# Four graph layers on one core: the first chunk of edges scattered a layer earlier, counts stored in shorter runs, three orders changed

## The chip, the cores and the metric

The kernel runs on one core of one Trainium2 chip. The metric is the time of one execution on the device, in microseconds (us), the median of several. The engines are TensorE (PE, with PEld for its weight loads), VectorE (DVE), ScalarE (ACT), GpSimd (POOL) and SyncE (SP); each works through its own list of instructions, and they meet at semaphores. SP, ACT and POOL issue DMAs.

## The reference

A node matrix `x` (3125 x 64, fp32) goes through four layers. Each is x = x + layer(relu(layernorm(x))). 100,000 edges `src`, `dst` (sorted by `dst`) are shared, and `edge_attr_64` holds 64 values for each.

```python
# layer 0: attention over each edge's 4 heads
score = einsum('ehd,ehd->eh', Q[src], K[dst]) / 8
attn = softmax(score, axis=1)
h_new = segment_sum(V[src] * attn[:, :, None], dst)      # then @ Wo, + h, layernorm
# layer 1: two Chebyshev convolutions, each with two propagations
prop(h) = zeros.at[row].add(w[:, None] * h[col])         # w = -dinv[row]*dinv[col], no self loops
# layer 2: messages
message = relu(h[edge_index[1]] + edge_attr_64)
m = segment_sum(message, edge_index[0])                  # (1+eps)*h + m, then two dense layers
# layer 3: attention over the incoming edges of each node
out = segment_sum(alpha * z[src], dst)
```

## The kernel before, in words

Stages follow each other, each a block that all engines enter and leave together. `front` builds tables. `attend` (line 710) is layer 0. `spread` (line 1065) is layer 1 and the messages of layer 2, for which the edges have to lie in the order of `src`. `mlp` and `gat` are the rest.

**attend.** The loop runs over 100 items (a group of 1000 edges, as 8 tiles of 125, and a window of nodes), two a turn. For each, SP issues `spot`, `edges`, `rwin` and `dstrow` (lines 761 to 777). POOL gathers 8 tiles of source rows for the next item (line 805) once PE has weighed with the item before them (lines 996, 998). PE counts edges by node pair (line 1045) and VectorE adds that into the count matrix A (line 887, `add_counts`). VectorE multiplies scores (lines 873, 881), reads the next item's place (`place`, lines 841 to 849), then does the softmax over 4 heads (lines 911 to 923) and lays the weights into AO (line 925), on which PE weighs again. After the loop SP clears a row behind the sorted edges, issues the six loads of the first chunk of edges (`bring_half`, line 698, twice: features, node numbers, places), and only then the last `spot` and `edges`, for a gather whose rows are not used (item 100).

**spread, first phase.** A holds counts in bf16 as [128, 25 blocks, 3200]. ACT stores it in five pieces of 4,000 KB to `S.counts` in DRAM (`keep`, line 1424): two at the start, then at block rows 1, 4 and 7 of the turning. The turning makes A symmetric in its use: 84 `groups` of up to four pairs of blocks, transposed by PE (lines 1261, 1263) into three pairs of PSUM banks and copied back by VectorE (line 1567) and ACT (line 1432). PE waits for `kept[i // 5]` before a block row is overwritten. Ahead of it, PE transposes the sums of layer 0 (line 1248, 25 blocks) and VectorE adds them to T0 (line 1562), which SP loads. Then come diagonal, row sums (line 1281), the layer norm, dense parts, and four propagations of 625 matmuls (line 1331).

Beside all that, POOL scatters the edges into `S.sorted`, 40 chunks of 20 indirect DMAs (line 1229). SP waits for a half chunk's scatters, says so on `ready`, and brings the half after it (`both`, line 1180). SP does 23 chunks so, waits for the last propagation (line 1203), loads the counts back (`again`) beside 12 more, and does the rest.

**spread, second phase.** The edge loop runs over 40 items of four groups of six or seven blocks. PE gathers node rows by one-hot matmuls (line 1391), VectorE adds the features (line 1733), compares node numbers (`there`, line 1723), and splits relu(message) into three bf16 pieces, with ACT for the first two (lines 1537, 1539): remainder (line 1737), one-hot `lo` (line 1740), lowest piece (line 1743). PE then scatters them by matmul (line 1401) after waiting for `lo` and `low`. ACT loads sorted edges for an item once `ready` covers it.

Of the kernel before, what the change touches and what calls it, by code (L numbers as in the profile page):

```python
# [34 lines left out]
P = 128  # L35
N = 3125
D = 64
# [672 lines left out]
def attend(nc, I, S, sb, sem):  # L710
# [39 lines left out]
    with nc.Block() as block:  # L750

        @block.sync
        def _(sp):
            n = pairs_of(sp)

            def begin(i, s):
# [23 lines left out]
            sp.wait_ge(S.cleared, 16 * S.clears)  # L780
            r = sp.value_load(S.ovn[0:1, 2:3], min_val=0, max_val=E)
            sp.dma_start(S.sorted[bass.ds(r + OVB, P), :], S.zrow[0:ROW].unsqueeze(0).to_broadcast([P, ROW])).then_inc(S.tail, 16)
            sp.wait_ge(S.padded, 1)
            for hf in range(2):
                bring_half(nc, I, S, sp, 0, hf)
            g, b = begin(n * 2, 0)
            line(g, n * 2)

        @block.gpsimd
        def _(g):  # L790
# [21 lines left out]
            with g.Fori(0, n) as j:  # L812
                for s in range(2):
                    i = j * 2 + s
                    gather(i + 1, 1 - s, j * 16 + 16 + 16 * s)
            for t in range(T):
                g.wait_ge(got[0][t], n * 16 + 16)

        @block.vector
        def _(v):  # L820
# [31 lines left out]
            with v.Fori(0, pairs_of(v)) as j:  # L852
                for s in range(2):
# [64 lines left out]
                    v.tensor_tensor(S.hpw[:, bass.ds(before, W)], S.hpw[:, bass.ds(before, W)], S.ps[0:D, 3584:3584 + W],  # L918
                                    ALU.add).then_inc(q["proj_free"], 1)
# [6 lines left out]
                                    a4.unsqueeze(3).to_broadcast([TP, T, H, SUB]), ALU.mult).then_inc(q["ao"], 1)  # L926
                    assert own.n == STEPS + s, (own.n, s)
# [137 lines left out]
def spread(nc, I, S, sb, sem):  # L1065
# [72 lines left out]
    qr = {n: sem("r_" + n) for n in ("sc0", "sc1", "ready", "carrier", "acarrier")}  # L1138
# [10 lines left out]
    counts = S.A.rearrange("p (b k n) -> p b k n", b=NB, k=2)  # L1149
    AFTER = 23  # L1150
    TAKE = 2
# [12 lines left out]
    with nc.Block() as block:  # L1164

        @block.sync
        def _(sp):
# [11 lines left out]
            def both(c):  # L1179

                for hf in range(2):
                    sp.wait_ge(qr[f"sc{hf}"], c * (16 * HALF) + 16 * HALF)
                    sp.sem_inc(qr["ready"], 1)
                    bring_half(nc, I, S, sp, c + 1, hf)
# [5 lines left out]
            with sp.Fori(0, AFTER) as c:  # L1190
# [18 lines left out]
            for hf in range(2):  # L1209
                sp.wait_ge(qr[f"sc{hf}"], C2 * 16 * HALF)  # L1210
                sp.sem_inc(qr["ready"], 1)
# [6 lines left out]
        def _(g):  # L1218
# [4 lines left out]
            g.wait_ge(S.tail, 16)  # L1223
            with g.Fori(0, C2) as c:
                for hf in range(2):
                    g.wait_ge(S.landed[hf], c * 48 + 48)
                    g.sem_inc(qr["carrier"], 1)
                    for t in range(HALF):
                        g.indirect_dma_start(out=S.sorted, out_offset=bass.IndirectOffsetOnAxis(ap=to[:, hf, t:t + 1], axis=0),  # L1229
                                             in_=load[:, hf, t, :], in_offset=None).then_inc(qr[f"sc{hf}"], 16)  # L1230
# [12 lines left out]
        def _(pe):  # L1243

            for b in range(NB):
                if b % 8 == 0 and b >= 16:
                    pe.wait_ge(q["hpt_free"], b // 8 - 1)
                mm = pe.transpose(S.ps[:, 3072 + 512 * (b // 8 % 2) + D * (b % 8):3072 + 512 * (b // 8 % 2) + D * (b % 8) + D],
                                  S.hpT[:, b * P:(b + 1) * P], S.ident[0:D, 0:D])
                if b % 8 == 7 or b == NB - 1:  # L1250
                    mm.then_inc(q["hpt"], 1)
# [118 lines left out]
            with pe.Fori(0, pairs_of(pe)) as jj:  # L1370
                for s in range(2):
# [48 lines left out]
        def _(act):  # L1420
# [97 lines left out]
            def bring(i, s, g, b):  # L1518
# [3 lines left out]
                act.wait_ge(qr["ready"], g * 2 + 2)  # L1522
# [30 lines left out]
        def _(v):  # L1553
# [4 lines left out]
            v.wait_ge(q["h"], 16)  # L1558
            for n in range(4):
                v.wait_ge(q["hpt"], n + 1)  # L1560
                c = min(8, NB - 8 * n)
                v.tensor_tensor(T0[:, 8 * n:8 * n + c, :], T0[:, 8 * n:8 * n + c, :],
                                S.bank[6 + n % 2][:, 0:c * D].rearrange("p (b f) -> p b f", f=D), ALU.add).then_inc(q["hpt_free"], 1)
            v.wait_ge(q["hpt_free"], 4)
            for n, (i, j, c) in enumerate(groups):
                v.wait_ge(q["pair"], n + 1)
# [157 lines left out]

            begin(0, 0, 16)
            there(0, 0, 0)
            with v.Fori(0, pairs_of(v)) as jj:
                for s in range(2):
                    i = jj * 2 + s
                    for n in range(GN):  # L1730
# [3 lines left out]
                                        es[:, s, cols, 0:D], ALU.add).then_inc(qm["x"], 1)  # L1734
                        there(1 - k, n + 1, i * GN)
# [431 lines left out]
def build(nc, I, out):  # L2167
    with ExitStack() as ctx:
# [24 lines left out]
        S.landed = [nc.alloc_semaphore(f"landed{hf}") for hf in range(2)]  # L2193
        S.ps = ctx.enter_context(nc.psum_tensor("ps", [P, 4096], F32))
# [12 lines left out]
        S.counts = dram("counts", [NB, 2, P, NP // 2], BF16)  # L2207
# [53 lines left out]
```

## Time and profile before

| | us |
|---|---|
| median of 3 runs | 4082.64 |
| lowest, highest | 4072.29, 4088.93 |
| profiled execution | 4078.07 |
| its span, first to last instruction | 4076.3 |
| VectorE busy | 2238.4 (55%) |
| TensorE busy, weight loads | 1936.6 (48%), 1342.4 |
| GpSimd busy | 1592.5 (39%) |
| ScalarE busy | 1209.9 (30%) |
| mean granted TensorE clock | 0.697 of full |

Stages on the trace: front 0 to 207, attend to 1693, spread to about 3719, mlp to about 3860, gat to the end. Times in the rows are us from the span's start. A row of a timeline gives start, duration, engine, line, operation and count, and in brackets how long the engine was idle before it and what released it. A busy share of the whole span says little here, as stages have different limits.

### The profile page before, as it was taken

How to read it: one execution, taken by the hardware profiler on the slowest of the kernel's cores; microseconds unless marked ns; L12 is line 12 of the kernel's file. 1: busy time of each engine (PE TensorE's matmuls, PEld its weight loads, DVE VectorE, ACT ScalarE, POOL GpSimd, SP SyncE). 2: the span in 40 equal slices, each digit the busy share in tenths (PEclk: the TensorE clock that was granted, in tenths of full speed). 3: DMA queues.
4: the chain of work that ended last, by engine and by line, in shares of the span. 5: the costliest groups of instructions: out<-in, count | busy, mean ns of one | idle time of the engine just before them, and what ended most of it. 6: DMA issues, size and time to landing. Idle time of an engine off the chain costs nothing. (4 is left out here: it accounts for less than half of the span.)

```text
span 4076.3 us, 62411 instructions
## 1 busy us (share of the span) xinstructions
PE 1936.6 (48%) x16923; PEld 1342.4 (33%) x16923; DVE 2238.4 (55%) x4872; ACT 1209.9 (30%) x3818; POOL 1592.5 (39%) x1665
## 2 busy tenths in 40 slices
PE   5835544454444444330223249992211255655377
PEld 4623333333333333220111126661111245545222
DVE  6876766666676776430211013323211399997899
ACT  1154444444444444230001002100000133334744
POOL 0055555555555555456766640006667400000000
PEclk8966666666666666665555569995555598896599
DMA  8611111111111111542222210004443222221000
GB/s 277 249 42 40 40 40 40 40 40 40 40 40 40 40 40 40 172 124 55 59 52 53 52 34 1 0 11 138 136 115 102 61 75 83 74 82 42 0 0 8
DMA packets 399312, 266.91 MB, mean 65 GB/s; under 512 B 321473, under 2 KB 349310, under 8 KB 399090
## 3 DMA queue, kind: packets, MB, share of 16 engines
q1 hardware_dynamic: 306278, 87.81, 10.1%
q10 hardware_dynamic: 41488, 118.96, 8.1%
q0 software_dynamic: 51488, 59.40, 6.0%
q8 instruction: 34, 0.56, 0.1%
q14 instruction: 24, 0.19, 0.0%
HBM read 158.59 MB, written 107.47 MB: 65 GB/s over the span
## 5 line engine op out<-in xcount | busy, mean ns | idle before, releaser
L1229 POOL DMA_INDIRECT sorted_edges<-r_load,r_to x800 | 792.0, 990 | 736.3 <-DMA r_to<-places 439.6
L805 POOL DMA_INDIRECT hsrc<-h,edges x808 | 778.4, 963 | 693.5 <-PE ps L998 460.1
L873 DVE TENSOR_TENSOR prod<-ps,hsrc 125x1024 f32<-125x1024 f32 x200 | 245.0, 1225 | 323.3 <-remote 180.1
L996 PE MATMUL ps<-blank 128*64 128x160 bf16 x101 | 31.5, 312 | 590.2 <-remote 579.3
L1401 PE MATMUL ps<-R,w_work 128*128 128x64 bf16 x3000 | 145.1, 206 | 272.3 <-DVE R L1743 148.2
L1537 ACT ACTIVATE R<-w_work 128x384 bf16<-128x384 f32 (+1 forms) x160 | 85.8, 536 | 617.6 <-DVE w_work L1733 506.5
L1733 DVE TENSOR_TENSOR w_work<-ps,w_work 128x384 f32<-128x384 f32 (+1 forms) x160 | 91.2, 570 | 306.3 <-remote 296.6
L1391 PE MATMUL ps<-R 128*128 128x64 bf16 x3000 | 142.9, 208 | 225.5 <-issue 132.7
L1331 PE MATMUL ps<-R,A 128*128 128x192 bf16 x1250 | 183.0, 267 | 138.8 <-issue 136.0
L864 DVE TENSOR_SCALAR hot<-ramp,small 125x400 bf16<-125x400 int16 x800 | 219.6, 326 | 49.9 <-issue 47.7
L952 ACT ACTIVATE lo<-ramp,edges 125x128 bf16<-125x128 int16 x808 | 246.8, 387 | 0.0
L962 ACT ACTIVATE prod<-prod 125x64 f32<-125x64 f32 x800 | 194.1, 245 | 152.3 <-DVE prod L873 150.8
L1045 PE MATMUL ps<-hot,lo 125*128 125x400 bf16 (+2 forms) x1000 | 231.7, 400 | 0.0
L1401 PEld LDWEIGHTS ps<-R,w_work 128*128 128x128 bf16 x3000 | 121.4, 106 | 304.4 <-DVE w_work L1740 170.8
L996 PEld LDWEIGHTS ps<-blank 128*64 128x64 bf16 x101 | 12.8, 127 | 615.7 <-issue 615.7
L1391 PEld LDWEIGHTS ps<-R 128*128 128x128 bf16 x3000 | 118.9, 107 | 244.2 <-issue 133.6
L1641 DVE TENSOR_REDUCE c_red<-ps 128x64 f32<-128x192 f32 x100 | 35.7, 357 | 291.4 <-remote 162.8
L998 PE MATMUL ps<-AO,hsrc 125*64 125x64 f32 x1616 | 193.2, 314 | 0.0
L881 DVE TENSOR_REDUCE small<-prod 125x12 f32<-125x768 f32 x200 | 189.9, 949 | 3.4
L1331 PEld LDWEIGHTS ps<-R,A 128*128 x1250 | 124.3, 100 | 197.8 <-issue 162.2
L998 PEld LDWEIGHTS ps<-AO,hsrc 125*64 125x64 f32 x1616 | 184.5, 226 | 0.0
L1567 DVE CAST A<-ps 128x512 bf16<-128x512 f32 (+2 forms) x84 | 48.3, 628 | 233.1 <-DMA A<-in_src_dram 161.5
(414 smaller groups left out, 4419.4 us busy)
## 6 DMA issues: line engine op xcount, KB each, us to landing
w_work<-sorted_edges ACTq DMA_DIRECT2D x42, 1000.0 KB
sorted_edges<-A ACTq DMA_DIRECT2D x25, 1000.0 KB, 7.3
r_load<-in_edge_attr_dram SPq DMA_DIRECT2D x80, 312.5 KB
dstrow<-dst_rows SPq DMA_DIRECT2D x101, 234.4 KB
counts<-A ACTq DMA_DIRECT2D x5, 4000.0 KB, 30.2
A<-counts SPq DMA_DIRECT2D x12, 1600.0 KB
sorted_edges<-A ACTq DMA_DIRECT2D x3, 5000.0 KB, 28.7
hsrc<-h,edges POOLq DMA_INDIRECT x808
```

What stands on the lines that cost most here:

```text
L805: g.indirect_dma_start(out=hsrc[:, s, t, :], out_offset=None, in_=S.h0[:, :], in_offset=bass.IndirectOffsetOnAxis(ap=edges.bitcast(I32)[:, ...
L864: v.tensor_scalar(hot[0:TP, t, :], S.ramp[0:TP, OFF[t] * NB:OFF[t] * NB + SK], key[:, t:t + 1], None, ALU.is_equal).then_inc(q["hot"], 1)
L873: v.tensor_tensor(prod[0:TP, :].rearrange("p (t h f) -> p t h f", t=HT, h=H), S.ps[0:TP, hf * 1024:(hf + 1) * 1024].rearrange("p (t h f) - ...
L881: return own.did(v.tensor_reduce(score[:, hf * HT * H:(hf + 1) * HT * H - BYACT], prod[0:TP, 0:HT * H * D - BYACT * D].rearrange("p (c f) ...
L952: op = nc.scalar.activation(lo[0:TP, s, t, :], S.ramp[0:TP, 0:P], ACT.Square, bias=edges[0:TP, s, 3, t:t + 1])
L962: op = nc.scalar.activation(prod[0:TP, c * D:(c + 1) * D], prod[0:TP, c * D:(c + 1) * D], ACT.Copy, accum_out=score[:, hf * HT * H + c:hf ...
L998: mm = pe.matmul(sums.rearrange("d (h w) -> d h w", h=H)[:, :, OFF[t]:OFF[t] + SUB], hsrc[0:TP, s, t, :], AO[0:TP, t, :, :], start=False, ...
L1045: mm = pe.matmul(S.ps[:, at0 + c0:at0 + c1], lo[0:TP, s, t, :], hot[0:TP, t, c0 - k0:c1 - k0], start=False, stop=False, skip_group_check=True)
L1229: g.indirect_dma_start(out=S.sorted, out_offset=bass.IndirectOffsetOnAxis(ap=to[:, hf, t:t + 1], axis=0), in_=load[:, hf, t, :], in_offset ...
L1331: mm = pe.matmul(S.bank[m][:, 0:SP3 * D], S.A[:, bass.ds(i * (UN * P) + (j * NP + m * P), P)], part[:, j * SP3 * D:(j + 1) * SP3 * D], sta ...
L1391: mm = pe.matmul(S.bank[2 + k][:, b * D:(b + 1) * D], ohT[:, k, b * P:(b + 1) * P], hw[:, s1, d, :], start=(d == 0), stop=(d == SP3 - 1))
L1401: mm = pe.matmul(acc[:, GROUPS[n][0] + b, :], lo[:, k, b, :], mp[:, k, b, d, :], start=False, stop=False, skip_group_check=True)
```

## The change

1. *First chunk.* In `attend`, SP clears the row and issues the six loads of chunk 0 ahead of the item loop. POOL scatters chunk 0 behind its last gather, and SP then waits for these scatters and brings chunk 1. The loops of `spread` start at chunk 1. The semaphores of scattering and `ready` now live across the stages.
2. *Counts.* `S.counts` is [25, 5, 128, 640] for [25, 2, 128, 1600], in bf16: DRAM runs of 1,280 B for 3,200 B, for the stores and the loads.
3. *Sums.* Transposing the sums and adding them to T0 happens at group 42 of the turning's 84.
4. *Softmax.* In `attend`, VectorE takes maximum and difference right behind the sums, before `place`; exponent, reciprocal and AO follow, and adding the counts and the projected window come last.
5. *Lowest piece.* In the edge loop, line 1743's subtraction is done behind the next group's message. PE's scatter waits for one more.

```diff
@@ attend, sync
+            sp.wait_ge(S.cleared, 16 * S.clears)
+            r = sp.value_load(S.ovn[0:1, 2:3], min_val=0, max_val=E)
+            sp.dma_start(S.sorted[bass.ds(r + OVB, P), :], ...).then_inc(S.tail, 16)
...
+            sp.wait_ge(S.padded, 1)
+            for hf in range(2):
+                bring_half(nc, I, S, sp, 0, hf)
             with sp.Fori(0, n) as j:
...
             g, b = begin(n * 2, 0)
             line(g, n * 2)
+            for hf in range(2):
+                sp.wait_ge(S.sc[hf], 16 * HALF)
+                sp.sem_inc(S.ready, 1)
+                bring_half(nc, I, S, sp, 1, hf)
@@ attend, gpsimd, behind the gather loop
+            g.wait_ge(S.tail, 16)
+            for hf in range(2):
+                g.wait_ge(S.landed[hf], 48)
+                g.sem_inc(q["carrier"], 1)
+                for t in range(HALF):
+                    g.indirect_dma_start(out=S.sorted, ...).then_inc(S.sc[hf], 16)
@@ attend, vector
+                    own.settle(summed)
+                    v.wait_ge(q["summed"], 2 * i + 4)
+                    own.step(v.tensor_reduce(top, s4, AX.X, ALU.max))
+                    v.tensor_tensor(s4, s4, over(top, [TP, T, H]), ALU.subtract).then_inc(q["soft"], 1)
                     v.sem_inc(q["spot_free"], 1)
                     v.wait_ge(q["hot"], T * i + T)
                     v.sem_inc(q["edges_free"], 1)
                     place(own, i + 1, 1 - s, j * 16 + 16 + 16 * s)
-                    own.settle(summed)
-                    v.wait_ge(q["summed"], 2 * i + 4)
-                    topped = own.did(v.tensor_reduce(top, s4, AX.X, ALU.max))
-                    v.wait_ge(q["counted"], i + 1)
-                    add_counts(0)
-                    own.settle(topped)
-                    v.tensor_tensor(s4, s4, over(top, [TP, T, H]), ALU.subtract).then_inc(q["soft"], 1)
-                    add_counts(1)
-                    v.wait_ge(q["proj"], i + 2)
-                    v.tensor_tensor(S.hpw[:, bass.ds(before, W)], ...).then_inc(q["proj_free"], 1)
...
+                    v.wait_ge(q["counted"], i + 1)
+                    add_counts(0)
+                    add_counts(1)
+                    v.wait_ge(q["proj"], i + 2)
+                    v.tensor_tensor(S.hpw[:, bass.ds(before, W)], ...).then_inc(q["proj_free"], 1)
@@ spread
-    counts = S.A.rearrange("p (b k n) -> p b k n", b=NB, k=2)
+    counts = S.A.rearrange("p (b k n) -> p b k n", b=NB, k=5)
+    MIDDLE = len(groups) // 2
@@ spread, sync
-            with sp.Fori(0, AFTER) as c:
+            with sp.Fori(1, AFTER) as c:
                 both(c)
@@ spread, gpsimd
-            g.wait_ge(S.tail, 16)
-            with g.Fori(0, C2) as c:
+            with g.Fori(1, C2) as c:
@@ spread, tensor
             for n, (i, j, c) in enumerate(groups):
+                if n == MIDDLE:
+                    bring_sums()
...
-                        pe.wait_ge(qm["low"], i * GN + n + 1)
+                        pe.wait_ge(qm["low"], i * GN + n + 2)
@@ spread, scalar, ahead of the edge loop
+            act.sem_inc(qm["mid"], 1)
@@ spread, vector
             for n, (i, j, c) in enumerate(groups):
+                if n == MIDDLE:
+                    add_sums()
...
+            def lowest_of(n, ahead):
+
+                k, m = n % 2, size(n)
+                v.wait_ge(qm["mid"], ahead + 1)
+                v.tensor_tensor(mp[:, k, 0:m, 2, :], msg[:, k, 0:m, :], mp[:, k, 0:m, 1, :], ALU.subtract).then_inc(qm["low"], 1)
...
+                        lowest_of((n - 1) % GN, i * GN + n)
                         there(1 - k, n + 1, i * GN)
...
-                        v.wait_ge(qm["mid"], i * GN + n + 1)
-                        v.tensor_tensor(mp[:, k, 0:m, 2, :], msg[:, k, 0:m, :], mp[:, k, 0:m, 1, :], ALU.subtract).then_inc(qm["low"], 1)
...
+            lowest_of(GN - 1, pairs_of(v) * (2 * GN))
@@ main
-        S.counts = dram("counts", [NB, 2, P, NP // 2], BF16)
+        S.counts = dram("counts", [NB, 5, P, NP // 5], BF16)
```

## Rows read from the trace of the kernel before

**Rows 1.** The page: POOL and TensorE's clock in 40 slices, digits are tenths.

```profile
POOL 0055555555555555456766640006667400000000
PEclk8966666666666666665555569995555598896599
```

**Rows 2.** Waits, whole span: engine, line, what it waited for; us, times, longest.

```profile
POOL hsrc L805 <- PE ps L998: 460.1, 97, 7.1
```

**Rows 3.** Timeline of POOL, end of layer one: start, us, instruction [idle before <-releaser].

```profile
1600.06 1.11 POOL L805 DMA_INDIRECT hsrc<-h,edges  x1 [5.00 <-PE ps L998]
...
1658.63 1.10 POOL L805 DMA_INDIRECT hsrc<-h,edges  x1 [4.82 <-PE ps L998]
```

**Rows 4.** Timelines of DVE and PE, one item of layer one.

```profile
1591.76 0.69 DVE L925 TENSOR_TENSOR AO<-at,small 125x512 f32<-125x512 bf16 x1
...
1597.25 0.31 PE L996 MATMUL ps<-blank 128*64 128x160 bf16 x1 [6.31 <-remote]
```

**Rows 5.** Timeline of POOL: scatters after its two long waits.

```profile
1760.90 0.97 POOL L1229 DMA_INDIRECT sorted_edges<-r_load,r_to  x1 [40.80 <-DMA r_to<-places]
...
2759.74 0.97 POOL L1229 DMA_INDIRECT sorted_edges<-r_load,r_to  x1 [344.92 <-DMA r_to<-places]
```

**Rows 6.** Windows: us, busy (count) of PE, PEld, DVE, ACT, POOL, PEclk, DMA, GB/s.

```profile
1720.00:1765.00 45.00, 34.74 (x453) 28.40 (x451) 34.92 (x63) 31.51 (x63) 3.28 (x5) 0.86 0.88 313
1765.00:2000.00 235.00, 17.36 (x138) 13.01 (x138) 12.37 (x20) 10.40 (x20) 164.32 (x171) 0.50 0.24 53
2000.00:2415.00 415.00, 121.87 (x517) 59.05 (x517) 59.07 (x183) 31.33 (x126) 284.89 (x287) 0.56 0.24 53
2475.00:2600.00 125.00, 114.41 (x869) 82.85 (x870) 43.91 (x174) 27.91 (x113) 0.00 (x0) 0.97 0.00 1
3300.00:3400.00 100.00, 57.78 (x1253) 50.32 (x1254) 91.81 (x174) 30.74 (x58) 0.00 (x0) 0.89 0.23 75
```

**Rows 7.** Timelines of DVE (turning) and PE (propagation) while POOL scatters.

```profile
1819.89 0.69 DVE L1567 CAST A<-ps 128x512 bf16<-128x512 f32 x1 [21.71 <-issue]
...
2255.73 0.32 PE L1331 MATMUL ps<-R,A 128*128 128x192 bf16 x1 [1.08 <-issue]
```

**Rows 8.** Timelines of SP (issues) and DVE, end of layer one.

```profile
1656.85 0.50 SPq L702 DMA_DIRECT2D r_load<-in_edge_attr_dram  x1
...
1664.90 0.32 SPq L702 DMA_DIRECT2D r_load<-in_edge_attr_dram  x1
...
1668.35 2.71 SPq L707 DMA_DIRECT2D r_to<-places  x1
...
1693.32 0.42 SPq L1168 DMA_DIRECT2D w_work<-h  x1
...
1689.20 0.19 DVE L931 TENSOR_TENSOR R<-R,ps 64x40 f32 x1 [5.75 <-PE ps L1011]
```

**Rows 9.** Timelines of SP and POOL, start of layer one.

```profile
212.62 0.40 SPq L761 DMA_DIRECT2D spot<-items  x1
...
217.57 1.15 POOL L805 DMA_INDIRECT hsrc<-h,edges  x1 [0.17 <-issue]
...
234.61 0.94 POOL L805 DMA_INDIRECT hsrc<-h,edges  x1 [7.15 <-PE ps L998]
```

**Rows 10.** The page: DMA queue, kind: packets, MB, share of 16 engines.

```profile
q1 hardware_dynamic: 306278, 87.81, 10.1%
q10 hardware_dynamic: 41488, 118.96, 8.1%
```

**Rows 11.** Timelines of ACT's issues and of DVE, start of stage two.

```profile
1695.45 12.53 ACTq L1424 DMA_DIRECT2D counts<-A  x1
...
1725.39 6.36 ACTq L1424 DMA_DIRECT2D counts<-A  x1
...
1716.91 1.28 DVE L1562 TENSOR_TENSOR w_work<-w_work,ps 128x512 f32<-128x512 f32 x2 [23.28 <-DMA w_work<-h]
```

**Rows 12.** Groups by line: busy us, mean ns, idle before, its releasers.

```profile
L1737 DVE SCALAR_TENSOR_TENSOR w_work<-w_work,R 128x384 f32<-128x384 f32 (+1 forms) x160 | 92.0, 575 | 34.1 <-ACT R L1537 24.5 <-issue 0.2
```

More of the change, by code:

```diff
@@ L754, in _ @@
             n = pairs_of(sp)
+            sp.wait_ge(S.cleared, 16 * S.clears)
+            r = sp.value_load(S.ovn[0:1, 2:3], min_val=0, max_val=E)
+            sp.dma_start(S.sorted[bass.ds(r + OVB, P), :], S.zrow[0:ROW].unsqueeze(0).to_broadcast([P, ROW])).then_inc(S.tail, 16)
             def begin(i, s):
@@ L778, in _ @@
                     line(g, i)
[L780 to L785, printed above, removed]
             g, b = begin(n * 2, 0)
             line(g, n * 2)
+            for hf in range(2):
+                sp.wait_ge(S.sc[hf], 16 * HALF)
+                sp.sem_inc(S.ready, 1)
+                bring_half(nc, I, S, sp, 1, hf)
         @block.gpsimd
@@ L815, in _ @@
                     gather(i + 1, 1 - s, j * 16 + 16 + 16 * s)
+            g.wait_ge(S.tail, 16)
[3 more added lines that the diff above has]
+                for t in range(HALF):
+                    g.indirect_dma_start(out=S.sorted, out_offset=bass.IndirectOffsetOnAxis(ap=S.to[:, hf, t:t + 1], axis=0),
+                                         in_=S.load[:, hf, t, :], in_offset=None).then_inc(S.sc[hf], 16)
             for t in range(T):
@@ L926, in _ @@
                                     a4.unsqueeze(3).to_broadcast([TP, T, H, SUB]), ALU.mult).then_inc(q["ao"], 1)
+                    v.wait_ge(q["counted"], i + 1)
+                    add_counts(0)
+                    add_counts(1)
+                    v.wait_ge(q["proj"], i + 2)
+                    v.tensor_tensor(S.hpw[:, bass.ds(before, W)], S.hpw[:, bass.ds(before, W)], S.ps[0:D, 3584:3584 + W],
+                                    ALU.add).then_inc(q["proj_free"], 1)
                     assert own.n == STEPS + s, (own.n, s)
@@ L1137, in spread @@
     cl = {n: sem("k_" + n) for n in ("tp", "xt", "y", "t", "y1", "yfree", "hi", "r", "mid", "lo", "out", "wd", "carrier")}
-    qr = {n: sem("r_" + n) for n in ("sc0", "sc1", "ready", "carrier", "acarrier")}
+    qr = {n: sem("r_" + n) for n in ("carrier", "acarrier")}
     qm = {n: sem("m_" + n) for n in (
@@ L1181, in both @@
                 for hf in range(2):
-                    sp.wait_ge(qr[f"sc{hf}"], c * (16 * HALF) + 16 * HALF)
-                    sp.sem_inc(qr["ready"], 1)
+                    sp.wait_ge(S.sc[hf], c * (16 * HALF) + 16 * HALF)
+                    sp.sem_inc(S.ready, 1)
                     bring_half(nc, I, S, sp, c + 1, hf)
@@ L1209, in _ @@
             for hf in range(2):
-                sp.wait_ge(qr[f"sc{hf}"], C2 * 16 * HALF)
-                sp.sem_inc(qr["ready"], 1)
+                sp.wait_ge(S.sc[hf], C2 * 16 * HALF)
+                sp.sem_inc(S.ready, 1)
             with sp.Fori(0, rest_of(sp)) as k:
@@ L1229, in _ @@
                         g.indirect_dma_start(out=S.sorted, out_offset=bass.IndirectOffsetOnAxis(ap=to[:, hf, t:t + 1], axis=0),
-                                             in_=load[:, hf, t, :], in_offset=None).then_inc(qr[f"sc{hf}"], 16)
+                                             in_=load[:, hf, t, :], in_offset=None).then_inc(S.sc[hf], 16)
             g.wait_ge(qc["stored"], 48)
@@ L1243, in _, with bring_sums @@
         def _(pe):
[L1245 to L1251, printed above, removed]
-            pe.wait_ge(kept[0], 16)
+            pe.wait_ge(kept[0], 16)
+            def bring_sums():
+                for b in range(NB):
+                    if b % 8 == 0 and b >= 16:
+                        pe.wait_ge(q["hpt_free"], b // 8 - 1)
+                    mm = pe.transpose(S.ps[:, 3072 + 512 * (b // 8 % 2) + D * (b % 8):3072 + 512 * (b // 8 % 2) + D * (b % 8) + D],
+                                      S.hpT[:, b * P:(b + 1) * P], S.ident[0:D, 0:D])
+                    if b % 8 == 7 or b == NB - 1:
+                        mm.then_inc(q["hpt"], 1)
             for n, (i, j, c) in enumerate(groups):
+                if n == MIDDLE:
+                    bring_sums()
                 if j == 0 and i % 5 == 0:
@@ L1521, in bring @@
                 act.dma_start(hw[:, s, :, :], S.h3[bass.ds(b, P)]).then_inc(qm[f"hw{s}"], 16)
-                act.wait_ge(qr["ready"], g * 2 + 2)
+                act.wait_ge(S.ready, g * 2 + 2)
                 act.dma_start(es[:, s, :, :], S.sorted[bass.ds(g * SLOTS, SLOTS), :].rearrange("(p b) c -> p b c", p=P)).then_inc(qm[f"es{s}"], 16)
+            act.sem_inc(qm["mid"], 1)
             act.wait_ge(qm["const"], 1)
@@ L1557, in _, with add_sums @@
             own.step(v.tensor_scalar(offdiag, S.identb[:, :], -1.0, 1.0, ALU.mult, ALU.add))
[L1558 to L1564, printed above, removed]
+            def add_sums():
+                v.wait_ge(q["h"], 16)
+                for n in range(4):
+                    v.wait_ge(q["hpt"], n + 1)
+                    c = min(8, NB - 8 * n)
+                    v.tensor_tensor(T0[:, 8 * n:8 * n + c, :], T0[:, 8 * n:8 * n + c, :],
+                                    S.bank[6 + n % 2][:, 0:c * D].rearrange("p (b f) -> p b f", f=D), ALU.add).then_inc(q["hpt_free"], 1)
+                v.wait_ge(q["hpt_free"], 4)
             for n, (i, j, c) in enumerate(groups):
+                if n == MIDDLE:
+                    add_sums()
                 v.wait_ge(q["pair"], n + 1)
@@ L2193, in build @@
         S.landed = [nc.alloc_semaphore(f"landed{hf}") for hf in range(2)]
+        S.sc = [nc.alloc_semaphore(f"scattered{hf}") for hf in range(2)]
+        S.ready = nc.alloc_semaphore("ready")
         S.ps = ctx.enter_context(nc.psum_tensor("ps", [P, 4096], F32))
```

2 lines of the change are left out of this document (removed).

## The prediction

> **What bounds the kernel now.** The view in slices comes first [rows 1]: POOL works in two blocks, all through the first layer (about 207 to 1693 us) and again in two stretches of the second stage, and through nearly all of the second block TensorE's clock reads 5 tenths, its level of 1.2 GHz. The chain of waits of this profile covers only the last layer, so I read each stretch by its own waits.
>
> First layer: POOL's largest wait is for PE's line 998 [rows 2]. Its bursts of 8 gathers start every 14.64 us ((1658.63 - 1600.06) / 4, [rows 3]), of which it is idle 4.8 to 5.0. In that gap PE weighs the item: line 996 starts at 1597.25, but VectorE had ended AO (line 925) at 1592.45 [rows 4], 4.8 us sooner. PE had waited for data that POOL brings. So the loop gathers, weighs and gathers, and VectorE's softmax has 4.8 us to spare.
>
> Second stage: POOL scatters 40 chunks of edges with 20 instructions each. After chunk 0 it waits 40.8 us for places that SP loads behind the layer's other inputs, then runs from 1760.9 to 2414.8 (2759.74 - 344.92), 28.4 us for each of 23 chunks [rows 5]. It scatters the last 16 from 2759.74, after SP has waited for the propagations. What PE does beside it is the point. From 1720 to 1765, POOL idle, VectorE has 63 instructions, nearly all turning copies. From 1765 to 2000, POOL busy, it has 20 [rows 6]. One turning group then takes 22.4 us, 21.7 of it waiting, and a propagation step shows one matmul each 1.40 us, idle for 1.08 before each [rows 7]. In 1765 to 2415 PE is busy 139 of 650 us; in 2475 to 2600, POOL silent, 114 of 125. So scattering time is all but lost to PE: 139/650 = 0.21 against 0.92, a loss of at least 0.77 (more, since half of that busy time is at the low clock level, 1.2 GHz). Behind it the edge loop is VectorE's: 91.8 of 100 us busy [rows 6].
>
> **The change part by part.** The sum is made on the profiled execution, 4078.07 us (span 4076.3 and 1.8 around it); the median of the three runs is 4.6 us higher.
>
> (1) Chunk 0 inside the first layer, its start. SP issues the zero row and six loads ahead of the item loop. At the end of the layer the same six occupy SP from 1656.85 to 1671.06, 14.2 us [rows 8]. The first `spot` issue moves from 212.62 to about 227.5. Gather 0 (217.57) needs its edge row and moves to about 232.4; 8 gathers of 1.25 us end at 242.4, and gather 1, at 234.61 now [rows 9], starts then: +8 us. Bounds: 0 if issues on a quiet queue are all as short as the 0.40 us of that `spot` issue; +15 if nothing hides.
>
> (2) The same, at the layer's end. The issues that made gather 100 late vanish: it starts one period after 1658.63, at 1673.3, and ends at 1683.1. The 20 scatters follow it in POOL's order, at 1.27 us each (28.4 a chunk less its pauses), until 1708.5. SP then waits for their landing (about 2 us) and issues the second half of chunk 1 (6.2 us, 1664.90 to 1671.06), until 1717. From the layer's last work at 1689.20 to SP's first issue of the next stage at 1693.32 lie 4.1 us now, and that gives 1721: +27.5 us. Nothing covers it, since that last work is VectorE's and PE's own. The bounds are 22 and 33.
>
> (3) One chunk fewer in the second stage: 28.4 us less of POOL while PE crawls. At a loss of 0.77 that is -22 us; -28 if all is lost; 0 if PE's leftover is what ends the stretch anyway. Alone, parts 1 to 3 are a loss of 13 us: a chunk hidden nowhere replaces one that was four-fifths exposed.
>
> (4) Counts in runs of 1,280 B for 3,200 B. What is stored stays at 20.5 MB, in 16,000 runs for 6,400. Two queues give a price by size [rows 10]: q10's packets take 4076 x 0.081 x 16 / 41,488 = 127 ns for 2.87 KB, q1's 4076 x 0.101 x 16 / 306,278 = 21.5 ns for 287 B, so about 9.7 ns and 0.041 ns for each byte: 141 and 62 ns for the two runs, and the stores take 62 us for 56. More matters that ACT's issues block. Two stores go out in 2 us, the third's issue lasts from 1695.45 to 1708, and a later one until 1731.75 [rows 11], with ACT's copies behind it and PE behind those (three pairs of banks). If an issue returns when the runs before it are taken, 2.5 times as many make these waits end at about +23, +35 and +48 us after the stage's start, for +15, none and +38. On the other side the sums no longer stand ahead: now the first turning copy waits for T0 until 1716.91, +23.6 [rows 11]. At 0.59 us a group, about 20 to 50 groups instead of 64 are turned when POOL returns (at +67.6 now, sooner if SP's loads pass through the smaller packets). Each group left costs more in the crawl than a propagation step does: in 22.4 us a turning group does 0.59 us worth of work, while 16 matmuls at 1.40 do about 2.3 (at full speed 125 us for 869, 0.14 each). That is 1.7 us lost a group, 24 to 75 us for 14 to 44 groups; nothing if the turning still gets its 45 quiet us. I take +32, one third in from the lower end, since fit and direction are clear but the blocking is only inferred. So phase one is +10 with part 3, bounds -28 and +75 (+90 when the pauses of POOL, in which PE now does other work, go to turning as well).
>
> For the sum it isn't needed, but the Trainium skill, "DMA: Bandwidth & Descriptors", Specifications, puts line rate at 512 B and up, by which the runs would cost nothing, not 6 us. Its section "Queues, rings and completion order" has each engine take turns between queues packet by packet, by which smaller packets of ACT let SP's loads through sooner. No row here shows either, as no run of 1,280 B stands in this trace.
>
> (5) Sums in the middle: the same 25 transposes and four additions, 3 us, at group 42. In the crawl they would be 25 steps of 1.4, 35 us. That is in the bound above.
>
> (6) The reload of counts: 12 loads of 1.6 MB beside the edge loop, each 4.5 to 5 us by the fit; VectorE's idle time hides them. 0, within 5.
>
> (7) Softmax right behind the sums: subtraction and AO end about 1 us sooner, the next `place` about 0.4 us later. AO has 4.8 us to spare [rows 4], `place` feeds scores that PE takes 6 us before the next weighing. 0, but 0.1 us an item is 10 us: bounds -10 and +15.
>
> (8) Low pieces one group later. Line 1737 has 34.1 us of idle ahead of it, 24.5 of it for ACT [rows 12], and line 1743 now fills that. What is late next is PE: its scatter starts later by VectorE's next message, and PE isn't far off: busy 57.8 of 100 us at a mean clock of 0.89, it would need 57.8 x 0.89 x 2 = 103 of them at the low level throughout, and there its scatter and gather can't be done between two messages. -15 us, bounds -42 and +12.
>
> Sum: 8 + 27.5 + 10 + 0 - 15 = +30.5, so 4108.6 us by the profiled execution and 4113 by the median; I say 4110.
>
> **The rivals.** *B, the turning drowns*: parts 4 and 5 reach their upper bound, fewer than 30 groups done before POOL returns. +35.5 + 90 - 15 = +110: 4190 us. For it: [rows 7]. Against it: stores still move 313 GB/s in the quiet stretch [rows 6], so bytes and not runs may set their pace.
>
> *C, faster*: the issues are bound by bytes, so that the turning starts when the first store lands, some 7 us sooner than now, and ends before POOL returns. Then 20 groups leave the crawl (20 x 1.7 = -34), a chunk gives its 28 and the edge loop its full 34: 35.5 - 7 - 34 - 28 - 15 = -48 to -67: about 4030 us. It decides when at least 75 of the 84 groups are turned before POOL's first burst of the stage ends its wait. For it: ACT's first two stores were taken at once.
>
> *D, nothing to be measured*: part 4 neutral and the edge loop's gain 15 to 25: 35.5 - 22 - 15 = 0: 4080 us. "Doesn't do what it says" is here too: scattering in the first layer hides nothing.
>
> **How the numbers follow.** Forecast A (+12 to +70) 0.40, B 0.18, C 0.27, D 0.15. The range leaves out half of B and a little of C: 4030 to 4190. About 0.5% (20 us) can be told from no change. Faster is C: 0.27. Same is D and a quarter of A: 0.25. Slower is the rest of A and B: 0.48.
>
> **What would show it.** Right: second stage starts about 1729 on the trace; POOL ends its first phase near 2425 or sooner; waits of ACT's stores end at +23, +35, +48; more than 20 copies of the turning beyond POOL's return; VectorE without idle time ahead of line 1737 and an item of the edge loop at 13.2 us for 13.8. Wrong: a stage that starts before 1710, an attend period other than 14.6, a turning finished in the quiet stretch, or a PE that doesn't crawl when POOL's scatters meet fewer stores.

## The result and the profile after

The changed kernel takes 4138.66 us (median; 4126.58 to 4146.78) for 4079.19 us of the kernel before, measured beside it: a ratio of 1.0129, with a 95% interval of 1.0104 to 1.0154. That is 53 us slower (42 to 63). Forecast was 4110, slower, in a range of 4030 to 4190. The profiled execution has a span of 4132.0 us for 4076.3.

The page of the kernel after, POOL and TensorE's clock in the same 40 slices as [rows 1], and the queue that stores the counts as in [rows 10]:

```profile
POOL 0055555555555555546666720005666500000000
PEclk8966566666666666555555669996555598996599
...
q10 hardware_dynamic: 51088, 118.96, 8.1%
```

The picture is the same: two blocks of POOL in the second stage, and TensorE's clock at 5 tenths under them. The 9,600 further packets of q10 are the 16,000 runs in place of 6,400.

**First layer.** Timelines of SP and POOL at its start, of POOL, PE and VectorE at its end, and SP's first issue of the second stage (start, us, instruction, idle before and its releaser), to be held against [rows 8, 9]:

```profile
227.95 0.39 SPq L764 DMA_DIRECT2D spot<-items  x1
...
231.64 1.14 POOL L809 DMA_INDIRECT hsrc<-h,edges  x1 [14.30 <-issue]
...
243.90 0.94 POOL L809 DMA_INDIRECT hsrc<-h,edges  x1 [2.10 <-remote]
...
1695.36 1.00 POOL L825 DMA_INDIRECT sorted_edges<-r_load,r_to  x1 [0.30 <-issue]
...
1719.57 0.97 POOL L825 DMA_INDIRECT sorted_edges<-r_load,r_to  x1 [0.30 <-issue]
...
1725.34 1.04 PE L1021 MATMUL ps<-U,Mo 64*64 64x40 f32 x8 [31.51 <-ACT U L955]
...
1728.01 0.41 SPq L1179 DMA_DIRECT2D w_work<-h  x1
```

Gather 1 starts at 243.90 for 234.61, the 20 scatters occupy POOL from 1695.36 to 1720.5, and the second stage starts at 1728.01 for 1693.32. The line before the last one shows more than was asked: PE, whose last small work of the layer was done by 1689 before, stands for 31.5 us and goes on when the scatters have ended.

**Second stage, its quiet stretch.** ACT's issues of the stores, as in [rows 11]:

```profile
1728.03 24.21 ACTq L1438 DMA_DIRECT2D counts<-A  x3
...
1752.35 12.47 ACTq L1438 DMA_DIRECT2D counts<-A  x1
...
1767.07 10.88 ACTq L1438 DMA_DIRECT2D counts<-A  x1
```

They end 24.2, 36.8 and 49.9 us after the stage's start; +23, +35 and +48 were forecast. POOL's two returns after a long wait, as in [rows 5], and windows as in [rows 6] (us, then busy time and count of PE, PEld, VectorE, ACT and POOL, clock, DMA share, GB/s):

```profile
1795.16 0.97 POOL L1239 DMA_INDIRECT sorted_edges<-r_load,r_to  x1 [40.48 <-DMA r_to<-places]
...
2820.99 0.97 POOL L1239 DMA_INDIRECT sorted_edges<-r_load,r_to  x1 [401.38 <-DMA r_to<-places]
```

```profile
1755.00:1795.00 40.00, 20.68 (x246) 18.04 (x247) 18.90 (x35) 16.96 (x36) 0.00 (x0) 0.69 1.00 352
1795.00:2250.00 455.00, 43.52 (x386) 35.06 (x386) 34.79 (x63) 26.52 (x48) 314.55 (x326) 0.52 0.24 54
3350.00:3450.00 100.00, 52.31 (x1332) 47.68 (x1329) 94.17 (x179) 32.39 (x61) 0.00 (x0) 0.95 0.26 86
```

POOL is back 67.2 us after the stage's start, as before (67.6). In that time VectorE had begun its copies of 38 turning groups, for 59 before; the other 46 lasted until +483 us, and the diagonal follows at +490 (+318 before). Then POOL's wait for the propagations' end is 401.4 us for 344.9: work that PE had not done beside the scatters. From the stage's start to POOL's second return, which is called phase one from here on, it takes 1093.0 us for 1066.4.

**Edge loop.** VectorE is busy 94.2 of 100 us for 91.8, and the remainder's group, as in [rows 12]:

```profile
L1764 DVE SCALAR_TENSOR_TENSOR w_work<-w_work,R 128x384 f32<-128x384 f32 (+1 forms) x160 | 91.3, 570 | 18.7 <-ACT R L1552 17.9
```

An item beside no scatters takes 13.4 us (median between starts) for 13.8. The whole way from POOL's second return to the end of the program is shorter by 5.5 us only (1311.0 us for 1316.6): 4 items start beside the scatters for 6, so more of them come behind.

On the two profiled executions the difference is so made up: 34.7 us up to the second stage's start, 26.6 in phase one, -5.5 behind it, together 55.7.

### The profile page after: what moved, and what is told of

It is laid out like the page before. It is cut to its first block and busy times, and to the rows that moved or that the text cites. A ratio compares the mean times of both kernels' runs of the same rounds, so it can differ in the third digit from the quotient of the medians.

```text
span 4132.0 us, 62400 instructions
## 1 busy us (share of the span) xinstructions
PE 1887.2 (46%) x16923; PEld 1328.9 (32%) x16923; DVE 2256.7 (55%) x4873; ACT 1210.3 (29%) x3818; POOL 1628.4 (39%) x1665
## 5 line engine op out<-in xcount | busy, mean ns | idle before, releaser
L1239 POOL DMA_INDIRECT sorted_edges<-r_load,r_to x780 | 771.1, 989 | 778.7 <-DMA r_to<-places 495.8
L809 POOL DMA_INDIRECT hsrc<-h,edges x808 | 815.9, 1010 | 661.8 <-PE ps L1008 426.4
L1415 PE MATMUL ps<-R,w_work 128*128 128x64 bf16 x3000 | 129.5, 203 | 461.2 <-DVE R L1749 368.6
L1587 DVE CAST A<-ps 128x512 bf16<-128x512 f32 (+2 forms) x84 | 50.2, 631 | 424.7 <-DMA A<-in_src_dram 308.9
L1275 PE MATMUL ps<-identb,A 128*128 128x128 bf16 x300 | 41.7, 277 | 379.5 <-DVE A L1587 195.3
L1034 PE MATMUL ps<-rwin,there 120*125 120x256 bf16 x800 | 139.7, 331 | 153.8 <-DVE there L859 81.3
L955 ACT COPY U<-ps 64x160 f32<-64x160 f32 x101 | 28.9, 286 | 594.8 <-PEq L1012 594.8
L1446 ACT CAST A<-ps 128x512 bf16<-128x512 f32 (+2 forms) x84 | 43.1, 543 | 442.9 <-DMA A<-in_src_dram 319.3
```

What stands on the lines that cost most here:

```text
L809: g.indirect_dma_start(out=hsrc[:, s, t, :], out_offset=None, in_=S.h0[:, :], in_offset=bass.IndirectOffsetOnAxis(ap=edges.bitcast(I32)[:, ...
L1034: mm = pe.matmul(S.ps[0:TP, t * 256:(t + 1) * 256], there[:, t * TP:(t + 1) * TP], rwin[:, s, :], start=True, stop=True, skip_group_check= ...
L1415: mm = pe.matmul(acc[:, GROUPS[n][0] + b, :], lo[:, k, b, :], mp[:, k, b, d, :], start=False, stop=False, skip_group_check=True)
```

## The experiments

Five kernels hold one part of the change each, on top of the kernel before.

**The chunk alone.**

```diff
@@ attend and spread: the edits of change 1, nothing else
+            for hf in range(2):
+                bring_half(nc, I, S, sp, 0, hf)
             with sp.Fori(0, n) as j:
...
-            with sp.Fori(0, AFTER) as c:
+            with sp.Fori(1, AFTER) as c:
```

> Part 1 of the change alone: the first chunk brought and scattered inside the first layer; the rest as in the kernel before. Theory (a chunk hidden nowhere): the first layer ends 31 to 35 us later (9 at its start, 22 to 27 behind its last gather) and POOL's first phase is 28 us shorter, of which 0.77 to 1 comes back: +5 to +13 us in all. Rival (the whole loss of the change is here): +40 us or more, with the turning no longer done before POOL returns. Rival (the scatters are absorbed): 0 or below, with the second stage starting before 1710.

Ratio 1.0015 (0.9993 to 1.0038; the 95% interval, here and below), +6 us. The first layer, from POOL's first instruction to SP's first issue of the next stage, takes 1525.2 us; over all profiles it is 1520.9 to 1528.3 in the five kernels with the chunk moved and 1486.1 to 1493.5 in nine without: means of 1524.4 and 1491.9, +32.5. Phase one takes 1033.8 us for 1066.4, -32.6, more than POOL's own 28.4. How far one profile can be trusted here is seen on two kernels whose edits don't touch phase one: with the softmax alone it takes 1061.6, with the lowest piece alone 1069.2. What follows: the chunk costs what it gives back.

**The counts alone.**

```diff
-    counts = S.A.rearrange("p (b k n) -> p b k n", b=NB, k=2)
+    counts = S.A.rearrange("p (b k n) -> p b k n", b=NB, k=5)
...
-        S.counts = dram("counts", [NB, 2, P, NP // 2], BF16)
+        S.counts = dram("counts", [NB, 5, P, NP // 5], BF16)
```

> Part 2 alone: counts stored in runs of 1,280 B. Theory (issues return when the runs before them are taken, so ACT's waits end at about +24, +37 and +50 us after the stage's start): about 40 of the 84 turning groups are done when POOL returns, for 64, and the time between the stage's start and POOL's second phase grows by 30 to 50 us: +25 to +50 us. Rival (bytes set the pace; the moved sums made the turning late): ACT's third issue ends at about +15 and the time is within 8 us of before.

Ratio 1.0054 (1.0026 to 1.0083), +22 us. ACT's issues in this kernel, whose second stage starts at 1699.27:

```profile
1699.28 24.31 ACTq L1424 DMA_DIRECT2D counts<-A  x3
...
1723.69 12.62 ACTq L1424 DMA_DIRECT2D counts<-A  x1
...
1738.57 10.88 ACTq L1424 DMA_DIRECT2D counts<-A  x1
```

Ends at +24.3, +37.0 and +50.2: the runs alone make these waits, and 40 groups are begun when POOL returns, for 59. The rival falls. But phase one grew by 12 us only (1078.3), where 30 to 50 were expected. The other 10 us of the loss are not explained: the rest of the program took 13 us longer in this profile, but 11 us longer in that of the softmax alone as well.

**The sums alone.**

```diff
             for n, (i, j, c) in enumerate(groups):
+                if n == MIDDLE:
+                    bring_sums()
```

> Part 3 alone: the sums of layer 0 transposed and added at group 42. Theory (only T0's late arrival is taken off the start of the turning): the first turning copy comes 3 to 10 us earlier than 25.5 us after the stage's start, some 5 to 15 more groups are done before POOL returns: -5 to -25 us. Rival (the sums fall into the crawl, 25 transposes at 1.4 us): +20 to +35 us. If the middle is reached in the quiet stretch the rival can't decide.

Ratio 1.0000 (0.9979 to 1.0021). The first copy comes at +15.6 us for +26.3, but 57 groups are begun when POOL returns for 59, and phase one takes the same 1066.4 us. The gain that was expected isn't there. ACT now reaches its fourth store at +17.1, sooner than before, and stands in it until +27.1 where before it stood 0.4 us: it is ACT's blocked issue and not T0 that holds the turning back.

**The softmax alone.** Its edit is change 4:

```diff
+                    v.tensor_tensor(s4, s4, over(top, [TP, T, H]), ALU.subtract).then_inc(q["soft"], 1)
                     v.sem_inc(q["spot_free"], 1)
...
                     place(own, i + 1, 1 - s, j * 16 + 16 + 16 * s)
```

> Part 4 alone: softmax behind the sums. Theory (AO has 4.8 us to spare, the softmax isn't on the loop's path): the median period of POOL's bursts stays 14.62 us within 0.05 and the time is within 6 us of before. Rival (the earlier AO frees PE's weighing for the items in which VectorE is late): 0.1 us or more an item, -10 us.

Ratio 1.0005 (0.9982 to 1.0029); the median time between POOL's bursts is 14.62 us, as before. Kernels with it inside the whole change show 14.58 to 14.61. Nothing that counts.

**The lowest piece alone.** Its edit is change 5:

```diff
+                        lowest_of((n - 1) % GN, i * GN + n)
                         there(1 - k, n + 1, i * GN)
```

> Part 5 alone: the lowest piece one group later. Theory: an item of the edge loop takes 13.3 us for 13.8, VectorE without idle time ahead of the remainder's line, and with some 35 items at that pace -15 to -20 us. Rival (PE's scatter and gather become the bound at the low clock): an item at 13.8 or more, 0 to +12 us.

Ratio 0.9973 (0.9948 to 0.9998), -11 us. An item takes 13.4 us for 13.8. Over 35 items that is 15 us; the profiled execution started 4 items beside the scatters for 6, which costs two of 13.4. Kernels without this edit started 4 (counts alone) to 6 as well, so that one or two more or less may be chance.

The five ratios add up to +19 us. The whole change loses 53, so 34 us are in how parts act together. Two kernels take one part back.

**The whole change, counts in long runs.**

```diff
-    counts = S.A.rearrange("p (b k n) -> p b k n", b=NB, k=5)
+    counts = S.A.rearrange("p (b k n) -> p b k n", b=NB, k=2)
...
-        S.counts = dram("counts", [NB, 5, P, NP // 5], BF16)
+        S.counts = dram("counts", [NB, 2, P, NP // 2], BF16)
```

> The whole change with the counts in runs of 3,200 B again. Theory (shorter runs block ACT, that leaves 42 groups for the crawl, and this is most of the loss): ACT's third issue ends near +15 us, 55 or more groups are turned when POOL returns, the first phase of the second stage (its first issue to POOL's second phase) takes 1035 us or less for 1093, and the whole is 40 to 60 us faster than the change, within 12 us of before. Rival (the loss is in moving the chunk and in the orders): phase one stays above 1070 us and the whole 35 us or more behind before.

Ratio to before 1.0001 (0.9985 to 1.0018), and so 1.3% (52 us) faster than the whole change. 57 groups are begun by +68 us, phase one takes 1036.6 us, 3 more than with the chunk alone. With the other parts beside them the short runs cost 52 us, not 22. (The diagonal, at +240 us, says less than it seems. The kernel before reaches it at +318, those with the softmax and the lowest piece alone at +242 and +296, all with 59 or 60 groups begun at POOL's return: from one profile to the next the rest of the turning goes at another pace, and phase one hardly moves with it.)

**The whole change, sums ahead of the turning.**

```diff
-                if n == MIDDLE:
-                    bring_sums()
...
+            bring_sums()
+            pe.wait_ge(kept[0], 16)
             for n, (i, j, c) in enumerate(groups):
```

> The whole change with the sums ahead of the turning again. Theory (the middle of the turning now coincides with POOL's return, so that the moved sums neither help nor hurt by more than their 3 us, while ACT's blocked issues decide): the time stays within 12 us of the change. Rival (the sums in the middle take the place of turning groups in the quiet stretch and hurt): 15 us or more faster than the change, with 43 or more groups done when POOL returns and the diagonal reached 80 us sooner, as with the counts alone (+409 us for +490).

(Shown in its sense: PE's transposes and VectorE's additions stand where they stood before.) Ratio 1.0044 (1.0019 to 1.0069): 0.85%, or 35 us, faster than the whole change. The theory fell here. ACT's waits are the same to 0.2 us, and 41 groups are begun at POOL's return for 38; but by +100 us it is 51 for 43. Phase one takes 1060.8 us for 1093.0, and the diagonal comes at +334 for +490. PE of the whole change, in the microseconds after POOL's return at 1795.16:

```profile
1796.66 1.22 PE L1261 MATMUL ps<-ident,R 64*128 64x64 f32 x16
1799.51 0.71 PE L1261 MATMUL ps<-ident,R 64*128 64x64 f32 x8 [1.63 <-DVE w_work L1579]
1802.98 0.37 PE L1261 MATMUL ps<-ident,R 64*128 64x64 f32 x1 [2.76 <-DVE w_work L1579]
...
1814.42 0.61 PE L1275 MATMUL ps<-identb,A 128*128 128x128 bf16 x4 [9.04 <-issue]
```

The transposes of the sums (L1261), with waits for VectorE between, fill 1796.66 to 1803.3, and right behind them PE starts to stall (9.04 us for "issue"). With the sums ahead, POOL returns at 1806.5, and VectorE's copies go on, at 1809.32, 1810.78, 1813.64, 1816.51 and

```profile
1820.03 0.42 DVE L1577 CAST A<-ps 128x256 bf16<-128x256 f32 x1 [2.82 <-DMA A<-in_src_dram]
1830.56 0.69 DVE L1577 CAST A<-ps 128x512 bf16<-128x512 f32 x1 [10.11 <-DMA A<-in_src_dram]
```

before the first stall of 10.11 us. PE keeps its pace for some ten microseconds into a train of scatters. The sums stood in just those, because the short runs had made group 42 coincide with POOL's return. With long runs group 42 comes in the quiet stretch, and the place costs nothing. That the eight groups of difference make up the 35 us is argued, not shown: behind +100 us the groups came 9.3 us apart in one kernel and 7.0 in the other, which no edit explains, and another place for the sums wasn't tried.

**What the crawl hangs on.** Most of the time of this stage is neither the chunk's nor the counts': it is what PE loses beside POOL. Four kernels on that, first the kernel before with one wait more:

```diff
                     for t in range(HALF):
                         g.indirect_dma_start(out=S.sorted, ...).then_inc(qr[f"sc{hf}"], 16)
+                    g.wait_ge(qr[f"sc{hf}"], c * (16 * HALF) + 16 * HALF)
```

> The kernel before, with POOL waiting after each half chunk (10 scatters) of the second stage until they have landed. It tells how the crawl of PE hangs on POOL's bursts. Theory (long unbroken bursts of scatters starve PE's supply of instructions; it came back 4 us into a pause of 5.7 us and stayed fast for 7 to 15 us): pauses of about 2 us are too short for most of it: within 60 us of before, turning and edge items in the crawl a little quicker. Rival (any scatters slow PE, pauses only lengthen them): 40 chunks x 2 halves x 1.7 us = 136 us more POOL time of which four fifths is lost to PE: +100 us.

3734.2 us (two executions), a ratio of 0.9129 (0.9096 to 0.9163): some 355 us faster. Both expectations fell. POOL's pauses are short:

```profile
2004.56 0.97 POOL L1229 DMA_INDIRECT sorted_edges<-r_load,r_to  x1 [0.31 <-issue]
2007.88 0.97 POOL L1229 DMA_INDIRECT sorted_edges<-r_load,r_to  x1 [2.35 <-issue]
...
2022.37 0.96 POOL L1229 DMA_INDIRECT sorted_edges<-r_load,r_to  x1 [2.08 <-issue]
```

Pauses of 2.1 to 2.4 us after 10 scatters are enough. The diagonal comes at +112 us for +318, phase one takes 888 us for 1066, and 21 items of the edge loop start beside the scatters for 6, one each 23.4 us.

Longer pauses, by 20 tiny instructions on POOL behind the same wait:

```diff
+                    g.wait_ge(qr[f"sc{hf}"], c * (16 * HALF) + 16 * HALF)
+                    g.sem_inc(qr["carrier"], 1)
+                    for z in range(20):
+                        it = g.iota(idle[:, z * 5:z * 5 + 5], pattern=[[1, 5]], base=1, channel_multiplier=0)
+                    it.then_inc(paused, 1)
+                    g.wait_ge(paused, c * 2 + hf + 1)
+                    g.sem_inc(qr["carrier"], 1)
```

> The same with 20 tiny instructions on POOL after each landing, so that it issues no scatter for about 5 us after every 12.7. Theory (unbroken bursts): PE stays fast nearly throughout, the turning ends within 100 us of the stage's start for 318, the first phase is POOL's own at about 24 x 35 + 45 us = 890 us for 1066, and the whole is 200 to 500 us faster. Rival (any scatters slow PE): 80 x 4.5 = 360 us more POOL time, four fifths lost: +280 us.

3710.6 us (two executions), ratio 0.9072 (0.9026 to 0.9117). Some 380 us faster, within what the theory gave, with pauses of 4.1 to 4.4 us. The interval overlaps that of the shorter pause: that there is a pause counts for more than its length. In all these kernels POOL pauses by waiting until its scatters have landed. Whether it is the pause that helps, or that no more than 10 scatters are under way at a time, they don't tell apart; a pause without a wait for landing wasn't tried.

The whole change with the wait for landing:

```diff
+                    g.wait_ge(S.sc[hf], c * (16 * HALF) + 16 * HALF)
```

> The whole change, with POOL waiting after each 10 scatters of the second stage until they have landed. Theory (the loss of counts and sums is time in the crawl; with the crawl gone the 42 groups left over take some 60 us for 440): the turning is over by +170 us, the change is then worth what its parts are at PE's normal pace: +33 for the first layer, -30 for the chunk, -10 to -15 for the edge loop: 3715 to 3745 us, beside 3734 for the kernel before with the same waits. Rival (stores and sums hurt by themselves): 40 us or more behind that.

3779.9 us, ratio 0.9259 (0.9210 to 0.9309), about 50 us behind the kernel before with the same wait. The diagonal comes at +156 us for +112: 37 copies were begun at POOL's return, and the turning is late by 44 us. Phase one takes 890.7 us for 887.7, with a chunk fewer in it. So of the 42 us between the two profiles' spans (3779.1 for 3737.2) 36 lie ahead of the second stage, nearly all of it the first layer with the chunk in it, 3 in phase one and 3 behind it. The theory's range fell and the rival was right in size. Either the chunk fewer makes up for the late turning, or both count for little; no kernel separates the two.

The waits, with the lowest piece later and 26 chunks ahead of the propagations' end:

```diff
-    AFTER = 23
+    AFTER = 26
```

> The kernel before with the waits for landing, with part 5 (lowest piece one group later) and with 26 chunks ahead of the propagations' end for 23, to use the 141.5 us that POOL then waits. Theory (POOL and PE now share the second stage, and POOL's idle time is the slack): three chunks of 29.5 us move into the wait, of which PE loses some, and the tail of the edge loop is 0.4 us an item shorter: 30 to 80 us faster than 3734. Rival (PE is the bound in phase one and loses what POOL gains): within 20 us of 3734.

3747.0 us, ratio 0.9162 (0.9120 to 0.9203): no gain. The three chunks took 39 us out of POOL's wait (102.6 for 141.5) and lengthened phase one by 50 (938.1 for 887.7). The second phase of the scatters shrank by 90, but then the edge loop runs alone for longer: 17 items start beside the scatters for 21. POOL's idle time was not free to use: PE did work in it that it then had to do elsewhere (argued from these sums, not shown).

A wait after each 5 scatters, with the lowest piece later:

```diff
                     for t in range(HALF):
...
+                        if t == 4:
+                            g.wait_ge(qr[f"sc{hf}"], c * (16 * HALF) + 8 * HALF)
+                            g.sem_inc(qr["carrier"], 1)
+                    g.wait_ge(qr[f"sc{hf}"], c * (16 * HALF) + 16 * HALF)
```

> The kernel before with part 5 and with a wait for landing after each 5 scatters, for each 10. Theory (PE keeps its pace for some 5 us into a burst of scatters and loses it then, so bursts of 6.3 us leave it nearly whole): POOL needs about 35 us a chunk for 29.5, so that its first phase takes 800 us and sets the stage, the first propagation starts before +205 us for 220, an edge item beside the scatters takes 20 us or less for 23.4, and the whole is 3650 to 3710 us. Rival (the longer POOL time costs more than PE's better pace gives): 3740 us or more.

3580.8 us (3569.8 to 3587.8), ratio 0.8767 (0.8742 to 0.8793): 504 us faster than before, beyond what was expected, and the fastest of all. Part 5 is in it as well, which alone was worth 11. The first propagation starts at +194 us for +216 with the waits after 10, POOL takes 33.3 us a chunk over the first 15, and an edge item 20.6 us on average; 39 of the 40 now start beside the scatters. The window from 2100 to 2400 us, in the propagations, of the kernel before, with waits after 10, and with waits after 5:

```profile
2100.00:2400.00 300.00, 74.58 (x276) 37.69 (x276) 26.87 (x136) 25.72 (x115) 201.25 (x209) 0.52 0.24 52
```

```profile
2100.00:2400.00 300.00, 148.62 (x880) 108.35 (x880) 45.25 (x179) 29.08 (x115) 198.58 (x206) 0.69 0.23 51
```

```profile
2100.00:2400.00 300.00, 214.42 (x1613) 157.96 (x1612) 90.54 (x245) 24.03 (x88) 175.50 (x175) 0.84 0.26 62
```

PE's instructions go from 276 to 880 to 1,613 while POOL's scatters go from 209 to 206 to 175: one percent of POOL's rate, or sixteen, for three and six times the instructions of PE. The granted clock rises with it, 0.52, 0.69, 0.84.

## Why the prediction was right

The direction and the mechanism held, and the sum was +30 where +53 is measured, inside the range and within a factor of two. By its steps:

(1) *Start of the first layer*: gather 0 forecast at 232.4, seen at 231.64; gather 1 at 242.4, seen at 243.90, +9.3 for +8.

(2) *Its end*: the second stage was forecast at 1729 with both shifts, and starts at 1728.01. That it fits so well is luck in part. The scatters end at 1720.5 for the 1716.5 of the working, SP's last issue ends at 1727.6 for 1725, and the 4.1 us that were added behind it are 0.4. PE wasn't done by 1690 either but stood under the scatters until 1725, which by chance ends with SP's work.

(3) *A chunk fewer*: -22 forecast, -32.6 seen in the kernel with that part alone. PE's loss beside the scatters is nearer to all of the time than to 0.77; the bound of -28 was too narrow.

(4) *Counts*: the times of ACT's waits came to within 2 us. The Trainium skill, "DMA: Bandwidth & Descriptors", Specifications, holds 512 B enough for line rate. In bytes the trace agrees: over the 68 us from the stage's start the core moved 347 GB/s for 348 with the runs of 3,200 B. What it doesn't tell is the time for which an issuing engine stands: 24.2 us for 14.6 for three issues of the same bytes. By that rule alone part 4 would have been nothing; measured, it is 22 us alone and 52 in company. As for turns between queues packet by packet (same page, "Queues, rings and completion order"), SP's early loads did go out sooner, the first issue for a chunk of edges at +30 us for +55, but the places landed at the same +67.

(4) with (5), *what the turning loses*: this is the term that was mis-sized. +32 was taken for both; phase one shows 1093.0 - (1066.4 - 32.6) = +59 us. Two halves make it up. With the sums ahead of the turning phase one takes 1060.8 us, so that the shorter runs cost 27 us there, for 18 groups fewer at POOL's return than with the chunk alone. That is 1.5 us a group, near the 1.7 of the sum, but in the kernel with the counts alone it was 12 us for 19 groups, 0.6 each. The other 32 us come with the sums at group 42, and that is the step that failed: part 5 was costed at nothing unless "in the crawl", with 25 steps of 1.4 us, and the sum took nothing for it. The sums did come where the crawl begins.

The 1.7 itself was read from one spacing of 22.4 us between two copies [rows 7]. It is the longest in that trace. The last 16 copies of the turning come 12.9 us apart on average (from +100 us to +307), and the same working then gives 12.9 / 1.40 x 0.144 - 0.59 = 0.7 us a group. Nor were 64 groups turned when POOL returned in the kernel before, but 59. So a price that the rows put too high stood in for a term that was left out; that the sum came within its range is in part owed to this.

(6) and (7) *reload, softmax*: 0 and 0, and the softmax alone measures 0 within 12 us.

(8) *Lowest piece*: -15 forecast, -11 measured alone (-21 to -1), by the mechanism given: 34.1 us of idle time ahead of line 1737 fell to 18.7. In the changed kernel the stretch behind phase one gains 5.5 us only; that is the other 9 us by which the sum fell short.

Of the rivals, B (turning drowned, +110) had the mechanism, with half its size; C fell since ACT's stores did block; D would have been right with the counts left alone: that kernel is at 1.0001. What the prediction didn't see is the largest thing in the trace. It took POOL's scatters as a fixed tax on PE, and weighed 28 us of it against 35 elsewhere, when waits of about 2 us after every fifth scatter give 504 us back, with part 5.

## What to carry to other kernels

When an engine slows to a fixed step beside another engine's stream of instructions, the first experiment is to break that stream with short waits, before any work is moved out of its way. A store in shorter runs costs the issuing engine's time even where the bytes take no longer, so it does not belong on an engine that works in a tight chain. And a step that is put "into the middle" of a loop lands at a moment that other parts of the same change can shift: look at what else begins there.

## What was not expected of the hardware

A train of indirect DMAs on POOL, one each 1.27 us, lets PE keep its pace for about ten microseconds (in the changed kernel from 1795.2 to 1805.3). Then a weight load with its matmul takes PE 1.40 us in the propagations [rows 7], and at times it stands for 9 to 31 us. SP's loads aren't needed for it: in the first layer of the changed kernel PE stood from 1694 while SP issued nothing until 1709. DMA isn't full either (0.24 of its time). A pause of 2.1 to 2.4 us in the train, in which the scatters land, brings PE back.

A first suspect is the supply of code. The profile lists DMA queues of a kind that it calls "instruction". In the kernel before, from 1765 to 2415, the larger of the two shows (packets, MB, share of 16 engines):

```profile
q8 instruction: 5, 0.08, 0.1%
```

These five packets took 1.1 to 1.3 us each, and the four between 2475 and 2600, with POOL silent, 0.9 to 1.1. Loads as rare and as short as that don't account for hundreds of waits and for stalls of 9 us and more. What PE lacks the profile doesn't show ("issue" names no releaser), and this stays open.
